# Two PSUM banks for sampling units and three for fills, with stages moved by up to two slots

### What is the reference?

```python
x = x + _L0_conv_ref(_ln_c(x), L0_conv_weight, L0_conv_P, L0_conv_bias)
t = _to_tokens(x)
t = t + _L0_ffn_ref(_ln_t(t), ...)          # softmax over tokens, top 8, experts, scatter back
x = _from_tokens(t, x)
x = x + _L1_conv_ref(_ln_c(x), ...)         # deformable, 9 taps:
...
    samp = jax.vmap(sample_one)(input_feat, y0i, x0i, wy, wx)
    out = jnp.einsum('nckhw,ock->nohw', samp, dconv_w.reshape(O, C, 9))
...
t = _to_tokens(x)
t = t + _L1_ffn_ref(_ln_t(t), ...)          # softmax over 8 experts, top 2
x = _from_tokens(t, x)
```

### What does the change do?

In the windows' slots, units take banks 0 and 1 in turn (`n % 2`) and wait for the unit two before; fills take banks 2, 3 and 7 in turn. The tables of stages place many stages half a slot to two slots earlier or later (the unit of the tables is a beat of the front). The instructions and their number stay the same.

```diff
@@ -223,32 +223,32 @@
 BEAT = 18
 
 
-START_STAGES = (("pairsum", 2, 1, range(SH)), ("xsplit", 5, 1, (0, 1)), ("krow", 8, 9, range(1, YL)), ("kernel", 12, 1, range(SH, 2 * SH)),
-                ("pairsum", 20, 1, range(SH, 2 * SH)), ("kernel", 24, 1, range(2 * SH, 3 * SH)),
-                ("weights", 44, 1, (0,)), ("clear", 49, 1, (0,)), ("clear", 65, 1, (1,)))
-NORM_STAGES = (("mean0", 2, 1), ("centre0", 2.5, 1), ("square0", 3.5, 1), ("sum0", 4.5, 1), ("root0", 5.5, 1), ("scale0", 6.5, 1),
-               ("norm0", 11, 2), ("xsplit", 12, 2))
-
-
-FIRST_STAGES = (("mean1", 2, 1), ("centre1", 2.5, 1), ("square1", 3, 1), ("sum1", 4, 1), ("root1", 5, 1), ("scale1", 6, 1),
-                ("norm1", 8, 2), ("logits", 9, 2), ("max", 10, 1), ("exp", 11, 1), ("keep0", 12, 1), ("keep1", 13, 1),
-                ("keep2", 14, 1), ("keep3", 15, 1), ("keep4", 16, 1), ("gates_t", 17, 2), ("pooled", 18.5, 1),
+START_STAGES = (("pairsum", 1, 1, range(SH)), ("xsplit", 5, 1, (0, 1)), ("krow", 9, 9, range(1, YL)), ("kernel", 13, 1, range(SH, 2 * SH)),
+                ("pairsum", 21, 1, range(SH, 2 * SH)), ("kernel", 25, 1, range(2 * SH, 3 * SH)),
+                ("weights", 45, 1, (0,)), ("clear", 48, 1, (0,)), ("clear", 64, 1, (1,)))
+NORM_STAGES = (("mean0", 1.5, 1), ("centre0", 2, 1), ("square0", 3.5, 1), ("sum0", 4.5, 1), ("root0", 6, 1), ("scale0", 7, 1),
+               ("norm0", 10.5, 2), ("xsplit", 12, 2))
+
+
+FIRST_STAGES = (("mean1", 2, 1), ("centre1", 2, 1), ("square1", 3, 1), ("sum1", 3.5, 1), ("root1", 5, 1), ("scale1", 6, 1),
+                ("norm1", 8, 2), ("logits", 9, 2), ("max", 10, 1), ("exp", 11, 1), ("keep0", 12, 1), ("keep1", 12.5, 1),
+                ("keep2", 14, 1), ("keep3", 14.5, 1), ("keep4", 16, 1), ("gates_t", 17, 2), ("pooled", 19, 1),
                 ("hidden", 20, 1), ("hidden_t", 21.5, 1), ("experts", 23, 1), ("expert_t", 24, 1), ("mix", 25.5, 2),
                 ("mean2", 26.5, 1),
-                ("centre2", 27, 1), ("square2", 28, 1), ("sum2", 29, 1), ("root2", 30, 1), ("scale2", 31, 1))
-PLACE_STAGES = (("high2", 32.5, 1), ("low2", 33, 1), ("norm2", 34, 2), ("affine", 36, 4), ("sine", 37.5, 1), ("offsets", 39, 1), ("places", 40, 4),
-                ("split", 43, 1))
+                ("centre2", 27, 1), ("square2", 28, 1), ("sum2", 29.5, 1), ("root2", 30, 1), ("scale2", 30.5, 1))
+PLACE_STAGES = (("high2", 32.5, 1), ("low2", 33, 1), ("norm2", 34.5, 2), ("affine", 36, 4), ("sine", 37.5, 1), ("offsets", 38.5, 1), ("places", 40, 4),
+                ("split", 43.5, 1))
 PLACES_LATER = 12
 GRID_AT = 44.5
 
-LAST_STAGES = (("deform_t", 1, 2), ("mean3", 3, 1), ("centre3", 5, 1), ("square3", 6, 1), ("sum3", 7, 1), ("root3", 8, 1),
-               ("scale3", 9, 1), ("norm3", 12, 1), ("router", 14, 1), ("shift", 15, 1), ("rexp", 16, 1),
-               ("top0", 17, 9), ("top1", 18, 9),
-               ("top2", 19, 9), ("top3", 20, 9), ("top4", 21, 9), ("top5", 22, 9), ("top6", 23, 9), ("top7", 24, 9),
+LAST_STAGES = (("deform_t", 0, 2), ("mean3", 3, 1), ("centre3", 4, 1), ("square3", 5, 1), ("sum3", 6, 1), ("root3", 7, 1),
+               ("scale3", 8, 1), ("norm3", 11, 1), ("router", 13, 1), ("shift", 13, 1), ("rexp", 15, 1),
+               ("top0", 16, 9), ("top1", 17, 9),
+               ("top2", 18, 9), ("top3", 20, 9), ("top4", 21, 9), ("top5", 22, 9), ("top6", 23, 9), ("top7", 24, 9),
                ("top8", 25, 9),
                ("top_t", 27, 9))
-COPIES_AT, WIDEN_AT = ((15, 38), (15, 22)), ((10, 30), (10, 11))
-SPREAD_AT = (29, 46)
+COPIES_AT, WIDEN_AT = ((15, 36), (18, 18)), ((13, 30), (11, 14))
+SPREAD_AT = (27, 45)
 LOWER_ROWS = YB + 4
 
 
@@ -322,7 +322,7 @@
             front = len(plan)
         for name, i in stages:
             if name in filling:
-                at = len(plan) % FILLS if slot < DEFORM else (3, 7)[len(plan) % 2] if slot < LAST else (0, 1, 2, 3, 4, 5, 7)[len(plan) % 7]
+                at = len(plan) % FILLS if slot < DEFORM else (2, 3, 7)[len(plan) % 3] if slot < LAST else (0, 1, 2, 3, 4, 5, 7)[len(plan) % 7]
                 plan.append(((name, i), at))
     return plan, front
 
@@ -961,7 +961,7 @@
                 n = UNITS * st + u
                 dve.wait_ge(pair_full, n + 1)
                 nc.vector.tensor_tensor(sw[st % 2][:, u].rearrange("p t n a x -> p (t n a) x"),
-                                        bank[n % 3][0:WIN, 0:size].rearrange("p (k x) -> p k x", x=BW),
+                                        bank[n % 2][0:WIN, 0:size].rearrange("p (k x) -> p k x", x=BW),
                                         const("inside", WIN)[:, None, :].broadcast_to([WIN, BH * M4 * STEP, BW]), ALU.mult).then_inc(swdve_ready, 1)
 
             def z_copy(v):
@@ -1290,7 +1290,7 @@
             def relu(st, u):
                 n = UNITS * st + u
                 act.wait_ge(pair_full, n + 1)
-                nc.scalar.activation(sw[st % 2][:, u].rearrange("p t n a x -> p (t n a x)"), bank[n % 3][0:WIN, 0:size],
+                nc.scalar.activation(sw[st % 2][:, u].rearrange("p t n a x -> p (t n a x)"), bank[n % 2][0:WIN, 0:size],
                                      ACT.Relu).then_inc(swact_ready, 1)
 
             def z_copy(v):
@@ -1585,8 +1585,8 @@
 
                 n = UNITS * st + u
                 (b, xz, y0), (_, xz1, y1) = place_of(STEP * st), place_of(STEP * st + 1)
-                if n >= 3:
-                    pe.wait_ge(*unit_read(n - 3))
+                if n >= 2:
+                    pe.wait_ge(*unit_read(n - 2))
                 if u == 0:
                     for i in range(2):
                         pe.wait_ge(rows_in[i], 64 * (2 * b + 2))
@@ -1595,7 +1595,7 @@
                 rows, parts = (by_block[0], ROWS_DVE) if u in BY_DVE else (by_block[1], ROWS_ACT)
                 for t in range(BH):
                     src = rows[b % 2][:, :, min(y0, y1):max(y0, y1) + 1, t, xz] if xz == xz1 else rows[b % 2][:, :, y0, t]
-                    ins = mm(bank[n % 3][:, t * width:(t + 1) * width].rearrange("p (n a x) -> p n a x", n=M4, x=BW),
+                    ins = mm(bank[n % 2][:, t * width:(t + 1) * width].rearrange("p (n a x) -> p n a x", n=M4, x=BW),
                              factor[0:parts, u, t], src, start=True, stop=True)
                 ins.then_inc(pair_full, 1)
```

### Where does the old version spend its time?

The page is one execution under the profiler, slowest core; times in us unless marked ns, Lnnn a source line. Parts: engine busy times, 40 slices in busy tenths (PEclk is TensorE's granted clock), DMA queues, the critical chain, the costliest instruction groups (busy, mean ns, idle before and its releaser), DMA issues.

```text
span 566.2 us, 18423 instructions
## 1 busy us (share of the span) xinstructions
PE 469.0 (83%) x8000; PEld 351.8 (62%) x8000; DVE 351.2 (62%) x659; ACT 297.1 (52%) x520; POOL 142.0 (25%) x131
## 2 busy tenths in 40 slices
PE   0489799979995799869987797989887998899776
PEld 0457567646663568657765675766766777776443
DVE  5788844354344456652477688467697584886683
ACT  5233453366676486857745772456643444445421
POOL 1462350115314003350144321042440022100210
PEclk9999989989997999979998997999997996899758
DMA  8100100000012000110011100001210000000000
GB/s 229 47 1 2 43 8 1 2 0 1 1 26 63 21 2 4 48 40 19 2 42 39 39 3 3 2 3 29 51 57 1 18 18 2 3 4 18 1 15 28
DMA packets 8537, 13.29 MB, mean 23 GB/s; under 512 B 2157, under 2 KB 7425, under 8 KB 8425
## 3 DMA queue, kind: packets, MB, share of 16 engines
q1 hardware_dynamic: 8458, 12.12, 7.8%
HBM read 4.89 MB, written 1.61 MB: 11 GB/s over the span
## 4 chain that ended last, share of the span: by engine, by line
PE 44%; DVE 19%; issue 14%; POOL 11%; ACT 10%; DMA 1%; DVEq 0%; SPq 0%; ACTq 0%; POOLq 0%
PE bank L1443 7%; PE bank L1619 4%; PE bank L1644 4%; PE bank L1598 4%; POOL whole_lo L652 3%; PE bank L1565 2%; PE bank L1717 2%; PE bank L1556 2%; POOL cur L663 2%; PE bank L1674 2%; PE bank L1532 2%; DVE gx L1057 2%; PE bank L1578 2%; PE bank L1489 2%; POOL qb L626 2%
## 5 line engine op out<-in xcount | busy, mean ns | idle before, releaser
L963 DVE TENSOR_TENSOR sw<-bank,small 119x448 f32<-119x448 f32 x112 | 69.1, 618 | 27.4 <-PE bank L1598 26.1
L1619 PE MATMUL bank<-dconv_hi,cur 128*128 128x64 f16 (+1 forms) x784 | 71.1, 202 | 0.5 <-DVE zw L971 0.5
L1619 PE MATMUL bank<-dconv_lo,cur 128*128 128x64 f16 (+1 forms) x784 | 69.1, 202 | 0.0
L1644 PE MATMUL bank<-sw,zw 119*32 119x56 f32 x3136 | 61.8, 220 | 0.0
L1619 PEld LDWEIGHTS bank<-dconv_hi,cur 128*128 128x128 f16 x784 | 60.9, 102 | 1.2 <-DVE zw L971 0.8
L1619 PEld LDWEIGHTS bank<-dconv_lo,cur 128*128 128x128 f16 x784 | 58.4, 102 | 0.0
L1293 ACT ACTIVATE sw<-bank 119x448 f32<-119x448 f32 x84 | 45.7, 545 | 21.6 <-PE bank L1598 21.1
L1644 PEld LDWEIGHTS bank<-sw,zw 119*32 119x32 f32 x3136 | 46.2, 112 | 9.8 <-issue 4.6
L1300 ACT ACTIVATE zw<-bank 119x512 f32<-119x512 f32 x56 | 33.5, 597 | 33.1 <-PE bank L1619 33.0
L1598 PE MATMUL bank<-rows_dve,factor 128*128 128x112 f16 x448 | 43.8, 223 | 7.9 <-DVE sw L963 4.8
L971 DVE COPY zw<-bank 119x384 f32<-119x384 f32 x56 | 30.9, 553 | 31.2 <-PE bank L1619 30.3
(11 more groups left out here) (199 smaller groups left out, 1061.6 us busy)
## 6 DMA issues: line engine op xcount, KB each, us to landing
tok<-in_x SPq DMA_DIRECT2D x4, 392.0 KB
rows_dve<-whole_hi SPq DMA_DIRECT2D x16, 98.0 KB, 2.1
rows_dve<-whole_lo SPq DMA_DIRECT2D x16, 98.0 KB, 2.1
out<-yout SPq DMA_DIRECT2D x8, 196.0 KB, 1.9
rows_act<-whole_hi SPq DMA_DIRECT2D x16, 73.5 KB, 2.2
rows_act<-whole_lo SPq DMA_DIRECT2D x16, 73.5 KB, 2.2
factor<-in_c_factor SPq DMA_DIRECT2D x1, 896.0 KB
taps<-in_taps SPq DMA_DIRECT2D x1, 432.0 KB, 3.1
```

Of the source, the lines that this page charges most:

```text
L963: nc.vector.tensor_tensor(sw[st % 2][:, u].rearrange("p t n a x -> p (t n a) x"), bank[n % 3][0:WIN, 0:size].rearrange("p (k x) -> p k x", ...
L1619: ins = mm(to[:, :, pair * 2 * C:(pair + 1) * 2 * C], src, w[:, k:k + n], start=kk % ZSPLIT == 0 and pair == 0 and w is dconv_hi, stop=kk ...
L1644: ins = mm(to[n4 * C:(n4 + 1) * C], zw[:, v % 2, kk, n4 * C:(n4 + 1) * C], sw[st % 2][:, ks, :, n4, step_place(v)], start=False, stop=kk = ...
```

### How fast was the old version?

| what | value |
|---|---|
| median of 3 runs | 569.93 us (568.4 to 574.42) |
| the profiled execution: time, span | 568.06 us, 566.2 us |
| TensorE matmul busy | 469.0 us (83%), 8000 instructions |
| TensorE weight load busy | 351.8 us (62%) |
| VectorE busy | 351.2 us (62%) |
| ScalarE busy | 297.1 us (52%) |
| GpSimd busy | 142.0 us (25%) |
| mean granted TensorE clock | 0.925 |

### Did it help?

The changed kernel takes 548.81 us (median of 4 runs, 542.38 to 557.53), the kernel before 571.59 us (4 runs, 568.4 to 574.42). The change makes the kernel faster.

What follows compares the result with a forecast made beforehand. The prediction took TensorE to bound the kernel where the change acts. From 570 us it subtracted 3 us for the banks and 3 us for the new order, giving 564 us, with 554 to 577 us as the range.

Steps and rivals of the forecast that it cites:

- TensorE bounds the windows' slots: From 187 to 530 us TensorE is busy for 299.0 of 343 us, so at most 44 us can be won.
- the third fill bank takes off 9 of the 13.4 us: Grid matmul (line 1578): weight loads wait 9.8 us for `whole`, 3.6 for `colhat`; a third fill bank saves about 9.
- the lost unit bank adds 6 us at the sampling matmul: Sampling matmul (line 1598): with two unit banks the weight load's wait for VectorE's `sw` grows from 9.7 by 6 us.
- The forecast of 3 us for the banks: Windows' slots: about 9 us won at the grid matmul against 6 lost at the sampling matmul, together 3 us won.
- the new order is worth 3 us: Windows' slots: the moved stages change what stands before the waits and win 3 us, with little ground for the sign.
- banks and order simply add: Whole kernel: 3 us for the banks and 3 us for the new order were both subtracted from 570 us.
- the last 36 us are a chain of dependent steps and lose nothing: End of the kernel: its last 36 us, a chain of dependent steps, were to get no shorter.
- The strongest way to slower: Sampling matmul: two unit banks tie TensorE to VectorE's queue at 196 units, costing 12 us against 5 won: 577 us.

### Why was the prediction wrong?

The prediction was 564 us, with 554 to 577 as the range; the kernel takes 549 us (555 us in a second measurement), a ratio of 0.9525 (0.9411 to 0.964). The direction was right and the size too small by a factor of three to four (6 us forecast, 22.8 and 17.7 by the medians).

The main cause of the gain: TensorE stands idle less. With the new tables of stages it meets fewer operands and banks that aren't ready, and VectorE stops less too (at `whole` for 13.1 us in place of 17.2 with the tables alone); the third fill bank then removes the waits for unread banks that the tables leave at the grid matmul (line 1578) (10.3 us with the new tables alone, none in the whole change). TensorE's idle time over the whole span is 97.2 us before, 94.4 with the new banks alone, 84.8 with the new tables alone, and 75.2 and 72.8 us in two profiles of the whole change. Of the 25.7 us between the two fastest profiled runs, 13.9 are idle time in the windows' slots (43.2 to 29.3 us), 3.3 idle time in the front (18.7 to 15.4), 2.4 the shorter tail, 0.8 an earlier start of the first convolution; the rest, some 5 us, is busy time (141.1 to 138.2 us in the front, 293.9 to 291.7 in the windows), at a granted clock of 0.97 against 0.95 in the front, and of 0.95 and 0.96 against 0.95 and 0.93 in the windows. Those 5 us are not a steady part of the gain: in the second profile the same changed kernel was busy for 482.9 us in place of 465.4. Timed alone, the new tables gave 2.0% (560.8 us) and the new banks 0.3% (570.2 us, an interval that includes no change at all).

- That TensorE bounds the windows' slots, with 44 us of idle time to win at most there: right (43.2 us when cut at the work), and a third of it was won.
- That the third fill bank takes off 9 of the 13.4 us that the weight loads wait at the grid matmul: right. With the banks alone 4.1 us of the 13.4 were left. The matmul's waits there for VectorE's `whole` fell from 7.6 to 2.5 us, and in the whole change none was left.
- That the lost unit bank adds 6 us at the sampling matmul, to 15.7: too small by a factor of nearly three. With the banks alone the weight loads' waits for VectorE there went from 10.1 to 26.0 us, and those for ScalarE, which the forecast left out, from 1.7 to 8.9; the matmuls' waits rose from 7.8 to 25.7. The forecast of 3 us for the banks still came out near (1.8 us measured, 3.0 of idle time), and that was luck: waits that it did not count fell by as much, among them 5.4 us for the gates. With two unit banks and only two fill banks the unit wait rose by 13 us and the idle time of the stage did not rise (43.2 and 42.7 us). A wait ahead of one bank is mostly a stop that TensorE would otherwise have met elsewhere.
- That the new order is worth 3 us: this step failed. The moves were taken as small and given little ground even for their sign. The tables alone took 11.2 us off (572.0 to 560.8). Their share by idle time, measured on top of the new banks: 7.9 us in the windows' slots by the tables of the last expert stage, 3.6 by those of the stages before it (the front's tables). The sum also had no term for the front: its idle time fell by 3.3 us in the whole change, and by 2.8 with the tables alone (18.7 to 15.9).
- That banks and order simply add: they don't. The new banks save 3.0 us of idle time with the old tables and 8.8 us with the new. With the old tables and new banks the unit waits are 25.7 us; with the new tables and new banks 17.1. With the new tables and old banks the units wait only 4.6 us for VectorE, but the grid matmul waits 9.4 us for `whole`, and the transposes of the gates wait 5.0 us for the gates, which is not a wait for a bank.
- That the last 36 us are a chain of dependent steps and lose nothing: the tail behind the last window is 43.4 us long and went to 41.0. The tables of the last stage do it. TensorE's idle time in the tail is 13.4 to 13.8 us in the four kernels without them and 8.4 to 9.6 in the four profiles with them. The lower clock there (0.50 to 0.60 in place of 0.69) takes part or all of it back: the tail is 41.2 us with the tables alone, 42.4 with the new banks and the last stage's tables, and 43.7 in the second profile of the whole change.
- The strongest way to slower named two unit banks that tie TensorE to VectorE's queue, with 12 us more at the units. The tie is real and bigger than that (18 us), but it isn't additional idle time. The lost bank alone made the kernel 1.0% slower (577.9 us).

What stays open: the clock. With the new banks and the front's tables 26 us of the windows' slots run at half clock, with the new banks and the last stage's tables 57, at nearly the same idle time of TensorE in the first half, where most of the difference lies (20.6 and 21.2 us). That explains why the kernel with the larger saving in idle time gained less time (566.3 against 556.8 us). No run here changes the clock alone, so how much of the front tables' gain is theirs and how much only a better clock isn't settled. Nor is it shown why the lost unit bank costs 5.9 us without more idle time. Which single stage moves matter within each set was not tried.

### What carries over to other kernels?

Where two kinds of producers share the PSUM banks, don't sum the waits ahead of each kind: find the reader that stops, and ask where its stop reaches TensorE first. A change of the split alone moved 18 us of waits and gained 0.3%, which is within the noise; the split with an order in which TensorE waits less gained 3 to 4% by the medians. The list of waits gave no size for the changed program order here, so the range of such a forecast should reach a good part of the idle time that the order can touch. And a single profile of a kernel is one draw of the clock: compare idle and busy time apart.

### What did the runs show of the hardware?

The granted clock differs between kernels of the same instructions and between executions of one: 0.904 to 0.922 in thirteen runs of the kernel before (567.8 to 574.4 us), 0.899 to 0.911 in ten runs with the banks and the last stage's tables, 0.927 to 0.935 in four with the banks and the front's. Between the profiles of the last two, 31 us more at half clock in the windows' slots (57 and 26 us) came with 12 us more of busy time. The eight runs of the whole change spread over 16 us (542.4 to 558.8), with the clock between 0.904 and 0.932, so that a gain of 1% needs several of them.

The Trainium skill, "TensorE: Matmul & The Clock Gate", section "HAM oscillation — how this bites in real kernels", puts repeated falls to half clock down to waits of TensorE between groups of matmuls. Here the first halves of the windows' slots with 21.2 us of idle time (last stage's tables) and 20.6 us (front's tables) had clocks of 0.88 and 0.95, so the sum of the idle time alone doesn't tell which clock is granted.
